# Per-head sums of squared keys: squares as the stationary operand instead of the moving one

**Profiler page.** One profiled execution on the slowest core, in us unless ns is written; L12 is line 12 of the kernel. 1 busy time (PEld: TensorE's weight loads), 2 busy tenths in 40 slices (PEclk: granted clock), 3 DMA queues, 4 the chain that ended last, 5 costly groups with the idle time before them and its releaser, 6 DMA issues.

```text
span 2892.0 us, 56793 instructions
## 1 busy us (share of the span) xinstructions
PE 2847.1 (98%) x22849; PEld 1377.2 (48%) x22849; DVE 2030.4 (70%) x2470; ACT 1832.1 (63%) x3012; POOL 27.8 (1%) x38
## 2 busy tenths in 40 slices
PE   8999999999999999999999999999999999999999
PEld 4544444444444444454444444444444434444444
DVE  8677777777777777777777777777777786366541
ACT  5676666666666666677666666666666674363540
POOL 0000000000000000000000000000000000000110
PEclk9999999999999999999999999999999999999999
DMA  4200000000000000121000000000000004102640
GB/s 177 100 30 29 29 29 29 29 29 29 29 29 29 29 29 30 45 67 67 29 29 29 29 29 29 29 29 29 29 29 29 30 1 131 66 1 84 232 136 30
DMA packets 29563, 139.19 MB, mean 48 GB/s; under 512 B 3488, under 2 KB 3488, under 8 KB 21280
## 3 DMA queue, kind: packets, MB, share of 16 engines
q1 hardware_dynamic: 29472, 137.92, 13.7%
HBM read 135.81 MB, written 2.10 MB: 48 GB/s over the span
## 4 chain that ended last, share of the span: by engine, by line
PE 97%; DVE 2%; ACT 1%; issue 0%; DMA 0%; ACTq 0%; DVEq 0%
PE ps L1308 61%; PE ps L1369 16%; PE ps L1467 14%; PE ps L1403 1%; PE ps L1337 1%; PE ps L1345 1%; PE ps L698 1%; PE ps L707 1%; PE ps L717 1%; ACT arena L1015 0%; PE ps L1300 0%; PE ps L1381 0%; DVE bn L1073 0%; DVE ps L571 0%; DMA arena<-in_x 0%
## 5 line engine op out<-in xcount | busy, mean ns | idle before, releaser
L1308 PE MATMUL ps<-arena 128*128 128x256 f16 (+1 forms) x11072 | 1823.1, 320 | 6.6 <-DVE arena L1087 3.1
L1015 ACT ACTIVATE arena<-ps,arena 128x512 f32<-128x512 f32 x2048 | 1239.4, 689 | 644.2 <-PE ps L1467 633.8
L1308 PEld LDWEIGHTS ps<-arena 128*128 128x128 f16 x11072 | 1046.4, 98 | 847.8 <-issue 271.6
L1277 DVE TENSOR_TENSOR arena<-arena 128x2048 f32<-128x2048 f32 x504 | 1152.3, 2286 | 324.0 <-ACT arena L1015 323.6
L1369 PE MATMUL ps<-arena 128*32 128x512 f32 x4096 | 493.9, 598 | 4.1 <-DVE arena L1221 3.7
L1467 PE MATMUL ps<-arena 32*128 32x512 f16 x6144 | 429.7, 377 | 2.0 <-ACT arena L1015 1.6
L1205 DVE TENSOR_TENSOR arena<-ps,arena 128x512 f32<-128x512 f32 x248 | 171.3, 691 | 127.0 <-PE ps L1369 127.0
L1369 PEld LDWEIGHTS ps<-arena 128*32 128x32 f32 x4096 | 106.6, 109 | 264.5 <-issue 260.0
L1467 PEld LDWEIGHTS ps<-arena 32*128 32x128 f16 x6144 | 116.0, 92 | 234.3 <-issue 93.9
L1067 DVE SCALAR_TENSOR_TENSOR arena<-arena 128x1024 f16<-128x1024 f32 x128 | 155.5, 1217 | 7.2 <-ACT arena L881 7.2
L881 ACT ACTIVATE arena<-arena 128x1024 f16<-128x1024 f32 x128 | 137.7, 1078 | 0.0
(11 more groups left out here) (96 smaller groups left out, 842.4 us busy)
## 6 DMA issues: line engine op xcount, KB each, us to landing
arena<-in_ctx_t SPq DMA_DIRECT2D x64, 1024.0 KB, 4.8
arena<-in_wqkv_t SPq DMA_DIRECT2D x24, 512.0 KB, 4.1
arena<-in_wg_t SPq DMA_DIRECT2D x22, 512.0 KB, 3.5
arena<-in_wu_t SPq DMA_DIRECT2D x22, 512.0 KB, 4.7
arena<-in_wd_t SPq DMA_DIRECT2D x22, 512.0 KB, 4.9
arena<-in_wkv_t SPq DMA_DIRECT2D x16, 512.0 KB, 12.1
arena<-in_wq_t SPq DMA_DIRECT2D x8, 512.0 KB, 10.2
arena<-in_wproj_t SPq DMA_DIRECT2D x8, 512.0 KB, 3.5
```

Source lines behind the costliest of these rows:

```text
L1015: nc.scalar.activation(probs_of(s, u)[:, j], ps[:, SCORES + j, :], ACT.Exp, scale=rs_key[b][:, t, head:head + 1]).then_inc(probs_ready, 1)
L1277: ins = nc.vector.tensor_tensor(acc, acc, p_flat, ALU.add)
L1308: return nc.tensor.matmul(dst, left[a](d), right[b_](d), start=(i == 0), stop=last_item)
```

**Timings so far.**

| | us |
|---|---|
| median of 3 runs | 2890.5 (2890.46 to 2890.88) |
| profiled execution, its own time | 2893.85 |
| span of the profile | 2892.0 |
| TensorE matmul busy | 2847.1 (98%) |
| TensorE weight load busy | 1377.2 (48%) |
| VectorE busy | 2030.4 (70%) |
| ScalarE busy | 1832.1 (63%) |

**Reference program.**

```python
q = x @ Wq.T                      # x: 512 rows of 1024
k_raw = context @ Wk.T            # context: 8192 rows of 1024
v_raw = context @ Wv.T
kv = concatenate([k_raw, v_raw], -1).reshape(b, m, 32, 32, 2)
k, v = kv[..., 0], kv[..., 1]     # per head
q = _rmsnorm(q)                   # t * rsqrt(mean(t * t, -1) + 1e-6), per head
k = _rmsnorm(k)
attn = softmax(q @ k.T * 32 ** -0.5)
out = attn @ v
```

**Change tried.** The four matmuls of `sums`, whose moving operand was 256 columns of squares, become eight whose stationary operand is a 128x128 block of squares and whose moving operand is `head_ones`, 128x4, with a one where the partition belongs to the head. The sums land in PSUM with the context rows on the partitions and 32 columns (2 tiles of rows, 16 heads). The copy `sums_copy`, the transposes `turn_sums` and their two semaphores are gone, and `key_norms` reads the 32 columns from PSUM as one block.

```diff
-        key_sums = region(140, 1)
-        head_ones = region(141, 0.125)
+        head_ones = region(141, 4 / KB)
...
             for i in range(QUAD):
-                nc.gpsimd.memset(head_ones[32 * i:32 * i + 32, 8 * i:8 * i + 8], 1.0).then_inc(ident_ready, 1)
+                nc.gpsimd.memset(head_ones[32 * i:32 * i + 32, i:i + 1], 1.0).then_inc(ident_ready, 1)
...
-            def sums_copy(c, b):
+            def key_norms(c, b):
 
                 dve.wait_ge(sums_ready, c + 1)
-                nc.vector.tensor_copy(key_sums, ps[:, task_bank(SUMS, 1 - b), 0:CM]).then_inc(sums_out, 1)
-
-            def key_norms(c, b):
-
-                dve.wait_ge(sums_turned, c + 1)
                 unit = DH1 ** -0.5 / (ACT_SCALE * KEY_SCALE)
                 v = nt_v[:, 0:MT * HP]
-                turned = ps[:, task_bank(SUMS, 1 - b), CM:2 * CM].rearrange("p (t h r) -> p t h r", h=HP, r=8)[:, :, :, 0]
-                nc.vector.tensor_scalar(v.rearrange("p (t h) -> p t h", h=HP), turned, 1.0 / (DH1 * unit ** 2),
+                nc.vector.tensor_scalar(v, ps[:, task_bank(SUMS, 1 - b), 0:MT * HP], 1.0 / (DH1 * unit ** 2),
                                         1e-6 / unit ** 2, ALU.mult, ALU.add).then_inc(sums_taken, 1)
...
-                    if u == 2 and there(s, 1):
-                        sums_copy(s + 1, 1 - b)
...
             def sums(c, b):
 
                 pe.wait_ge(key_lo, c * 2 + 2)
-                for j in range(QUAD):
-                    last = nc.tensor.matmul(ps[32 * j:32 * j + 32, task_bank(SUMS, 1 - b), 0:CM], head_ones[:, :],
-                                            keys_sq[:, j, :], start=True, stop=True)
+                for t in range(MT):
+                    for j in range(QUAD):
+                        at = t * HP + QUAD * j
+                        last = nc.tensor.matmul(ps[:, task_bank(SUMS, 1 - b), at:at + QUAD],
+                                                keys_sq[:, j, t * P:(t + 1) * P], head_ones[:, :], start=True, stop=True)
                 last.then_inc(sums_ready, 1)
-
-            def turn_sums(c, b):
-
-                pe.wait_ge(sums_out, c + 1)
-                for t in range(MT):
-                    last = nc.tensor.transpose(ps[:, task_bank(SUMS, 1 - b), CM + t * P:CM + (t + 1) * P],
-                                               key_sums[:, t * P:(t + 1) * P], ident[:, :])
-                last.then_inc(sums_turned, 1)
...
-                    if u == 3 and there(s, 1):
-                        turn_sums(s + 1, 1 - b)
```

More of the change, by code:

```diff
@@ L172, in build_perceiver @@
         sums_ready = sem("sums_ready")
-        sums_out = sem("sums_out")
-        sums_turned = sem("sums_turned")
         sums_taken = sem("sums_taken")
@@ L1188, in _ @@
             q_low(3)
-            sums_copy(0, 0)
             steps0 = step_no[0]
@@ L1442, in _ @@
             pe.wait_ge(value_out, 1)
-            turn_sums(0, 0)
             value_items(0, 0, 0, 1, 0, 3 * DC)
```

**Predicted.** TensorE was taken to bound the kernel: 1.92 us of new loads against 0.83 us removed gives +1.09 us a stage, x64 = +70 us on 2890.5, about 2960 us, with a range of 2912 to 3025 us.

**Effect.** The kernel now needs 2.5% more time.

| | before | after |
|---|---|---|
| median, us | 2890.48 | 2964.15 (2962.64 to 2966.40) |
| ratio to before, 95% interval | | 1.0252 (1.0240 to 1.0265) |
| span of the profile, us | 2892.0 | 2963.6 |
| TensorE matmul busy, us | 2847.1 | 2918.4 |
| VectorE busy, us | 2030.4 | 2004.9 |

The account below looks back on a forecast made before the run.

Parts of the forecast that it names:

- TensorE sets the end: Where the change acts, TensorE is 97% of the chain of waits; VectorE's copy and the turned-sums wait are off that path.
- An f32 matmul is two instructions with a load each: New sums: eight f32 matmuls, each issued as two instructions with own weight loads, give 16 loads a stage.
- A load holds TensorE about 99 ns: New sums: a 128-column f32 load holds the load path about 99 ns, at about 0.77 ns a column.
- some 20 ns to change over: New sums: an estimated 20 ns added to each load, making 16 x 0.12 = 1.92 us a stage.
- the 184 ns itself: Case of new loads not overlapping at all: 16 x 0.184 = 2.94 us a stage, +135 us, about 3026 us.
- The removed sums and transposes are worth 0.83 us a stage: Old head sums and two transposes go: 0.83 us in each of 64 stages, 53 us in all.
- the 0.55 us of the old sums: Old stage, from first head-sum matmul at 1002.54 to next matmul at 1003.09: 0.55 us counted as removed.
- the removal of the transposes: Old stage, two transposes from 1006.54 to 1006.82: 0.28 us counted as removed.
- The sum: Per stage, 1.92 us of new loads against 0.83 us removed: +1.09 us, x64 = +70 us.
- The way to not slower: New loads pipeline at 47 ns or less; stage gains 0.08 us, about 2885 us; faster 0.06, within 0.2% 0.04.

**Why the prediction came close, and where its sum was off.**

The change turned the squares of the keys into the stationary operand: eight f32 matmuls of a 128x128 block and 4 moving columns in each of 64 stages, in place of four with 32-column tiles and two transposes. The kernel went from 2890.48 to 2964.15 us, ratio 1.0252 (1.0240 to 1.0265). The forecast was 2960 us, in a range of 2912 to 3025.

The main cause: a stage now has 16 full-width f32 weight loads in a row, each holding TensorE for 113 ns, with matmuls of 4 columns that give them nothing to hide behind. They take 1.81 us, the sums and transposes that they replace cost 0.67 us, and TensorE has next to no idle time to pay with: it is 97% of the chain of waits. The granted clock was the same (0.996 before, 0.997 after). Four runs, each the changed kernel with one edit, show the cause. With 32 moving columns in place of 4 the sums still took 1.81 us (2962.7 us), so the streamed columns aren't the cost. With loads of 64 columns in place of 128, and as many instructions, they took 1.02 us (2913.9 us), so the width of the load is. With f16 squares, one load a matmul and a cheaper one, they took 0.22 us (2860.4 us). With each sum matmul behind a 512-column matmul of the value projection, one of its two loads hid behind that matmul (2920.0 us), so it is the missing cover that lets the loads be paid in full.

Point by point:

- **TensorE sets the end, and VectorE's copy and the wait for the turned sums are off the path.** That held, but for a wait of some 0.05 us a stage for ScalarE (below). VectorE lost its copy of 0.41 us a stage and nearly all of its wait ahead of the norms (63.6 us in the whole kernel before, 1.5 after), and the kernel got slower.
- **An f32 matmul is two instructions with a load each, so 16 loads a stage.** That held: 1024 loads in 64 stages.
- **A load holds TensorE about 99 ns, plus some 20 ns to change over, 1.92 us a stage.** The size was near and a little high: 113 ns and 1.81 us. Its two parts were off in opposite ways. The 99 ns came from the durations of a 32-column and a 128-column load in the trace before, 110 and 184 ns: 74 ns for 96 columns, 0.77 ns each. Inside a row of such loads the starts lie 111.7 ns apart for 128 columns and 58.3 ns for 64 (the run with half-width loads), so a column costs 0.83 ns, 128 of them 107 ns, and the change-over 5 ns in place of the 20. The difference of two durations took the latency out; the 184 ns itself would have given 2.94 us and 3026 us. But the same trace had another 128-column f32 load, that of the transposes, at 140 ns, and the prediction gave no reason to take the 184 and not the 140, which would have made it 0.31 ns a column. As far as its reasons go, it was luck that the new loads are of the longer kind (191 ns in the trace after). The Trainium skill, "TensorE: Matmul & The Clock Gate", section "LDWEIGHTS (loading the stationary operand)", has a load take its columns divided by 1.2, in ns; as an estimate that is 107 for 128 columns and 53 for 64. The f32 runs agree in the slope (53 ns between the two widths) and lie 5 ns higher.
- **The removed sums and transposes are worth 0.83 us a stage.** This step was mis-sized. It took the distance from the first start of each group to the next group's start, and the old form's real price was 0.67 us: the stage was 35.95 us before, and 35.28 to 35.30 us once the new sums' own time is taken off, in the kernel with f16 squares and in the changed one. The traces show two places where the rest went. First, the value products ahead of the sums: they took 1.74 us and now take 1.85 us (1.741 and 1.854 as the medians of all stages). In both kernels sixteen of them take 1.74 us wherever a group of their own form (full height, 32 columns wide) follows, and 1.85 to 1.86 us wherever another form follows. The old sums had that form and the new ones haven't, so some 0.11 us for the change of form stood inside the 0.55 us of the old sums, between them and the projection, and didn't go with them. This is read from the traces; no run changed the form alone. Second, the scores after the old transposes: the projection there took 2.68 us and now takes 2.74 us, since without the transposes the scores come so early that they wait for ScalarE's exponential. It ends 0.04 us before their loads begin, where it had ended 0.28 us before them. So the removal of the transposes returned 0.22 us and not 0.28. Together, 0.83 - 0.11 - 0.06 = 0.66 us.
- **The sum.** It was +1.09 us a stage and +70 us. In truth 1.81 - 0.67 = +1.14 us from these two prices, +1.16 us from stage to stage, and +73.7 us measured. The new form was forecast 0.11 us too dear (7 us in 64 stages) and the old one 0.16 us (10 us), so the errors mostly cancelled. That the forecast missed by only 4 us is partly luck.
- **The way to not slower: loads that pipeline at 47 ns.** For f32 it didn't happen. With squares and ones in f16 it did, and further: 27.5 ns, and the kernel with it is at 0.9896 (0.9879 to 0.9912) of before.

**What to carry to other kernels.**

A matmul with a wide stationary operand and a few moving columns is priced by its weight loads: count them (two per f32 matmul here) and multiply by their distance in a stream. One duration overstates it (191 ns, against a distance of 112); the difference of durations at two widths came near here, but only with the right pair of rows. Where a trace has a row of such loads, take the distance of their starts. Before such an operand goes the long way into the array, look at its type: the same exchange of operands that cost 74 us in f32 gained 30 us against the kernel before with squares rounded to f16, whose effect on the accuracy has to be weighed by itself. The price of a group that goes is the length of the whole stage with and without it: a change of form that stood behind it stays, and a wait for another engine that it covered can come into the open.

**What the runs showed of the hardware that was not expected.**

- A full-width f16 load and its matmul of 4 columns took 27.5 ns (25 ns inside the row), against 113 ns for one f32 load and matmul and 226 ns for an f32 matmul with both its instructions. The Trainium skill, "TensorE: Matmul & The Clock Gate", section "Weight-path perf modes — Fast Weight Load (FWL) and DoubleRow", states a faster load for 128 weights of a type other than FP32, four times in theory for fp8 and about twice as measured. The ratio of f32 to f16 here, 113 to 27.5 with the matmul in it, is 4.1. Whether the load or the issue of the instructions sets the 27.5 ns isn't told apart by these runs.
- Streaming 32 f32 columns in place of 4 behind a full-width f32 load was free: 1.81 us for 16 instructions in both cases.
- One f32 load hid behind a 512-column f16 matmul on the same rows and columns of the array: the pair of sum instructions then took 0.14 us in place of 0.226.
- A change of form between groups of matmuls cost some 0.11 us: sixteen value products of 32 columns' width took 1.741 us with a group of their own form behind them and 1.854 to 1.857 us with any other, in the kernels before and after.
